# Constant products in TensorE's waits, an earlier square root, an early Gelu and a moved piece step in a MetaFormer block

## The chip, the cores and the metric

The kernel runs on one core of a Trainium2 chip. The metric is the device time of one execution in microseconds (us). A core has five engines that work side by side and wait for each other by semaphores: TensorE (PE in the profile, its weight loads PEld), VectorE (DVE), ScalarE (ACT), GpSimd (POOL) and SyncE (SP, which here only issues DMAs). TensorE writes to PSUM, eight banks of 128 x 512 f32; the others read it from there.

## The reference

The input x has 4 time steps, 32 images, 49 tokens and 128 channels, 6272 tokens in all. Two residual blocks follow each other.

```python
x = x + conv_ref(ln_c(x))             # spiking attention
t = t + ffn_ref(ln_t(t))              # mixture of experts, on the 6272 tokens

# conv_ref: lif() runs along the time steps: h = v + (x - v) * sigmoid(w);
#           spike = h >= 1;  v = h * (1 - spike)
q, k, v = (lif(xf @ W.T, w_lif) for each of Wq, Wk, Wv)       # 8 heads of 16 channels
y = lif(einsum(einsum(q, k) * 16 ** -0.5, v), wa)
out = lif(y @ Wp.T + bp, wp)

# ffn_ref, 8 experts, hidden size 512, the two best experts of each token
gate = softmax(xt @ Wg);  topv, topi = top_k(gate, 2);  topv /= sum(topv) + 1e-6
out = sum over e of (gelu(xt @ W1[e] + b1[e]) @ W2[e] + b2[e]) * scores[:, e]
```

The norms are layer norms over the 128 channels. Spikes are zeros and ones; all else is f32.

## The kernel before

The 6272 tokens are 49 tiles of 128 rows. The first residual block runs in **slots**: slot -1 prepares, slots 0 to 15 each bring one block of 8 images (392 tokens) through the projections, slots 16 to 20 drain. In each slot every engine has its own program written out in order; nothing is scheduled at run time but by semaphores. In a slot VectorE makes 8 steps of the leaky neurons for query, key, value and output projection together (lines 1456, 1468, 1478 of the profile), and between them, at the *points* 0 to 23, three to a step, whatever is due there: statistics and residuals of a norm group (`norm_stage`), gating of a group (`gate_stage`), and from slot 16 on a *piece step*. TensorE turns spikes (`turn_kv`, line 1587), multiplies keys with values (`key_value`, 1597) and with queries (`query`, 1606), makes the projections (`ring_item`, 1557 to 1571), turns finished output spikes back to rows (`turn_out`, 1619) and counts tokens for each expert (`count_before`, 1665). ScalarE copies results from PSUM to SBUF (`copy_item`, `copy_kvt`, `mask_kv`, `copy_y`), takes the square root of each norm group (`spread`, 675) and writes the normalised rows (`normalise`, 688).

The mixture of experts runs in 56 **pieces** of 256 rows, all of one expert. GpSimd scatters normalised rows by expert into HBM (`scatter`, 646); SyncE fetches them by piece; TensorE turns a piece (`turn_piece`, 1683), multiplies it with W1 (`up`, 1696, in full f32 for the first 12 pieces, later as three products, 1704 to 1706) and its Gelu with W2 (`down`, 1720). ScalarE makes the Gelu (`gelu`, 790); VectorE adds the bias (`add_b2`, 1264) into rows that GpSimd scatters by token (`send`, 631). Pieces 0 to 10 are already worked on in slots 16 to 19; the table `STEP_AT` says at which slot and point VectorE takes which piece step. Step k (`next_piece(k - 1)`) computes the target rows of piece k + 1 and adds the bias of piece k - 1, for which it waits for down(k - 1). TensorE's down(k) in turn waits until the bias of piece k - 1 has been added, as there is one bank for it.

In the first norm, VectorE takes the statistics of tiles 0 to 3, then of tiles 4 to 6; ScalarE takes a square root for each part (lines 805 and 675). The reciprocal behind the second root (line 1174), three normalised tiles and one small copy stand in VectorE's program ahead of its first step in slot 0. TensorE's first work is the turning of the four weights (1534), which it begins when they have landed and the constants are written; it then turns the normalised tiles (1557).

ScalarE loads a table with ACT_TABLE_LOAD where its function changes between Exp, Sqrt and Gelu; copies go with any of them here. `res_added` counts the residuals of norm 2 that have been added, five of them in slots 6 to 15; the sixth group (g = 5) has its residual in slot 17, at point 1 (`RESIDUAL_AT`).

## Time and profile before

| what | us |
|---|---|
| three runs | 449.96, 657.5, 452.06 |
| their median | 452.06 |
| the profiled execution | 450.26 |
| its span, from the first to the last instruction | 448.3 |
| busy in the span: PE, DVE, ACT, POOL | 334.5, 349.5, 287.8, 236.4 |
| share of the chain that ended last: PE, DVE, ACT, DMA | 49%, 34%, 6%, 4% |

The shares of the busy time are means over two parts with different engines in front, so the table is read together with the stretches and the order of time below. In a timeline, a row is a run of like instructions of one engine: its start and length in us from the span's start, then engine, line, operation, the tile written and those read, the shape and the count; in brackets stands how long the engine sat idle before it, and what ended that. A PE row's length holds the drain of its last instruction, so rows that follow each other can overlap. The granted clock is given as a share of full speed: 1.00 is 2.4 GHz, 0.50 is 1.2 GHz.

### The profile page before, as it was taken

The page shows a single profiled execution, that of the slowest core. Times are in us where ns is not written, and L with a number is a line of the kernel's source. Part 1 is how long each engine was busy: PE and PEld are TensorE (multiplying, and loading weights), DVE is VectorE, ACT ScalarE, POOL GpSimd, SP SyncE. Part 2 cuts the span into 40 slices and gives each one's busy share as a digit, 9 for nine tenths or more (in the row PEclk, how much of TensorE's full clock was granted, in tenths as well). Part 3 has the DMA queues.
Part 4 walks back from the last instruction along what each step waited for, and adds up shares of the span by engine and source line. Part 5 has one row for each costly group of instructions (what it writes and reads, how often), then busy time and mean ns, then how long its engine had stood idle before and what let it go on. Part 6 is the DMA issues. An engine that isn't in the chain of part 4 may idle for free.

```text
span 448.3 us, 9973 instructions
## 1 busy us (share of the span) xinstructions
PE 334.5 (75%) x2586; PEld 278.4 (62%) x2586; DVE 349.5 (78%) x1415; ACT 287.8 (64%) x689; POOL 236.4 (53%) x239
## 2 busy tenths in 40 slices
PE   2765768757367556354589998999999999999870
PEld 2442435424144334223379888999999899999870
DVE  5799999999999979999846566887555655589881
ACT  3576676667575584654577578666656566689761
POOL 6000000028378418665465677777777777756551
PEclk9978867667588856765589999999999999999995
DMA  5931111102221323425545433533333333926853
GB/s 147 293 111 29 18 20 18 20 22 61 49 49 39 56 62 61 124 87 156 137 131 150 137 94 108 154 88 89 91 87 86 86 86 95 327 75 188 261 154 106
DMA packets 63974, 46.52 MB, mean 104 GB/s; under 512 B 29345, under 2 KB 57033, under 8 KB 63920
## 3 DMA queue, kind: packets, MB, share of 16 engines
q1 hardware_dynamic: 55760, 32.00, 27.9%
q0 software_dynamic: 6720, 12.97, 9.4%
q10 hardware_dynamic: 1440, 0.94, 0.8%
q8 instruction: 22, 0.36, 0.4%
q14 instruction: 32, 0.26, 0.2%
HBM read 25.24 MB, written 19.91 MB: 101 GB/s over the span
## 4 chain that ended last, share of the span: by engine, by line
PE 49%; DVE 34%; ACT 6%; DMA 4%; issue 4%; DVEq 1%; POOL 0%; ACTq 0%; POOLq 0%; SPq 0%
PE PS L1720 20%; DVE U L1478 6%; DVE H_all L1456 6%; DVE VV L1468 5%; PE PS L1696 5%; PE PS L1704 5%; PE PS L1706 4%; PE PS L1705 4%; DVE stats L919 3%; PE PS L1566 3%; PE PS L1683 3%; ACT XN L688 2%; DMA rows_in<-by_expert 2%; DVE spikes L1490 2%; PE PS L1557 2%
## 5 line engine op out<-in xcount | busy, mean ns | idle before, releaser
L646 POOL DMA_INDIRECT by_expert<-XG,place x98 | 109.4, 1117 | 152.7 <-DVE place L1080 124.7
L631 POOL DMA_INDIRECT by_token<-osp,target x112 | 120.0, 1071 | 49.1 <-issue 48.2
L790 ACT ACTIVATE hid<-PS,b1c 128x256 f32<-128x256 f32 x224 | 89.1, 476 | 40.9 <-PE PS L1706 38.1
L1720 PE MATMUL PS<-W_s,hid 128*128 x896 | 109.1, 275 | 1.5 <-DVE osp L1264 1.5
L1720 PEld LDWEIGHTS PS<-W_s,hid 128*128 128x128 f32 x896 | 105.6, 192 | 2.4 <-issue 1.9
L1566 PE MATMUL PS<-xT,wT 128*128 128x392 f32 (+1 forms) x102 | 58.7, 704 | 1.4 <-ACT xT L699 1.4
L1264 DVE TENSOR_TENSOR osp<-PS,b2b 128x256 f32<-128x256 f32 x56 | 23.7, 423 | 45.0 <-PE PS L1720 44.3
L1704 PE MATMUL PS<-rows_high,w_high 128*128 128x256 f32 x176 | 53.4, 303 | 3.6 <-DVE rows_low L1248 2.5
L1468 DVE SCALAR_TENSOR_TENSOR VV<-H_all 128x98 f32<-128x98 f32 (+3 forms) x200 | 52.6, 282 | 1.2
L1706 PE MATMUL PS<-rows_high,w_low 128*128 128x256 f32 x176 | 49.6, 282 | 0.0
L1705 PE MATMUL PS<-rows_low,w_high 128*128 128x256 f32 x176 | 49.5, 281 | 0.0
L1456 DVE TENSOR_TENSOR H_all<-U,H_all 128x98 f32<-128x98 f32 (+3 forms) x176 | 47.5, 292 | 1.9 <-ACT H_all L709 1.1
L1478 DVE TENSOR_TENSOR U<-VV,OM 128x98 f32<-128x98 f32 (+3 forms) x176 | 47.5, 292 | 0.7
L718 ACT ACTIVATE KVT<-PS 128x1024 bf16<-128x1024 bf16 x16 | 16.4, 1024 | 38.6 <-PE PS L1587 38.6
L1704 PEld LDWEIGHTS PS<-rows_high,w_high 128*128 128x128 f32 x176 | 33.4, 189 | 4.6 <-DVE rows_low L1248 3.0
L731 ACT ACTIVATE KV<-PS,mask 128x128 bf16<-128x128 f32 x128 | 34.8, 383 | 1.4 <-PE PS L1597 1.4
L712 ACT ACTIVATE H_all<-PS,sg 128x392 f32<-128x392 f32 (+1 forms) x51 | 28.4, 594 | 11.0 <-PE PS L1566 10.9
L1705 PEld LDWEIGHTS PS<-rows_low,w_high 128*128 128x128 f32 x176 | 33.4, 190 | 0.0
L1706 PEld LDWEIGHTS PS<-rows_high,w_low 128*128 128x128 f32 x176 | 33.3, 189 | 0.0
L1566 PEld LDWEIGHTS PS<-xT,wT 128*128 128x128 f32 x102 | 24.5, 278 | 11.8 <-issue 5.7
L781 ACT ACTIVATE w_high<-xT 128x512 fp32r x44 | 27.8, 631 | 5.8 <-issue 2.7
L1236 DVE TENSOR_TENSOR w_low<-xT,w_high 128x512 fp32r<-128x512 f32 x44 | 30.0, 683 | 0.4 <-ACT w_high L781 0.4
(201 smaller groups left out, 562.4 us busy)
## 6 DMA issues: line engine op xcount, KB each, us to landing
rows_in<-by_expert SPq DMA_DIRECT2D x54, 130.0 KB
H_all<-by_token SPq DMA_DIRECT2D x4, 896.0 KB, 7.0
H_all<-in_L_ffn_W SPq DMA_DIRECT2D x12, 256.0 KB, 3.0
X<-in_x SPq DMA_DIRECT2D x6, 448.0 KB, 6.5
out<-X SPq DMA_DIRECT2D x6, 448.0 KB
xT<-in_L_ffn_W SPq DMA_DIRECT2D x4, 512.0 KB
by_token<-osp,target POOLq DMA_INDIRECT x112, 2.6
xT<-by_token SPq DMA_DIRECT2D x2, 896.0 KB, 11.2
```

The lines of the kernel that those rows point to most:

```text
L631: pool.indirect_dma_start(by_token, bass.IndirectOffsetOnAxis(ap=target[b][:, a:a + 1], axis=0), rows_out[b][:, a, :], None, bounds_check= ...
L646: pool.indirect_dma_start(by_expert, bass.IndirectOffsetOnAxis(ap=place[g % SENDING][:, k, r:r + 1], axis=0), XG[g % SENDING][:, r, :], No ...
L731: m = nc.scalar.activation(dst, src, ACT.Copy, scale=mask[:, head, 0:1])
L790: nc.scalar.activation(hid[b][:, hb, :], PS[:, UP_BANK + hb, 0:ROWS], ACT.Gelu, bias=b1c[:, bass.ds(e * HB + hb, 1)]).then_inc(gelu_done, 1)
L1456: added.append(do(v.tensor_tensor(h[:, part, st, :], U[:, part, :], h[:, part, st, :], ALU.add)))
L1468: cleared.append(do(v.scalar_tensor_tensor(VV[:, part, :], h[:, part, st, :], 1.0, h[:, part, st, :], ALU.is_lt, ALU.mult)))
L1478: mark = do(v.tensor_tensor(U[:, part, :], VV[:, part, :], OM[:, part, :], ALU.mult))
L1566: pe.matmul(bank[:, 0:n1 - n0], wT[:, w, :], xT[:, n0:n1], start=True, stop=True).then_inc(ring_done, 1)
L1704: pe.matmul(PS[:, UP_BANK + hb, 0:ROWS], high, rows, start=True, stop=False)
L1705: pe.matmul(PS[:, UP_BANK + hb, 0:ROWS], high, rows_l, start=False, stop=False)
L1706: pe.matmul(PS[:, UP_BANK + hb, 0:ROWS], low, rows, start=False, stop=True).then_inc(up_done, 1)
L1720: m = pe.matmul(PS[:, down_bank(j), a * 128:a * 128 + 128], hid[b % 2][:, hb, a * 128:a * 128 + 128], w2_rows[:, bass.ds(first * HB * C + ...
```

## The change

Five edits, all in the order or number of instructions.

1. TensorE multiplies the constant `ones` with itself, 16 times as soon as `ones` is written and 4 times after the first small product, into a bank that nobody reads then (`stay_busy`).
2. It multiplies a constant matrix with the split output weights, 8 times at the end of slot 15, and 2, 3 and 5 times in slot 16 (`stay_busy_late`), into the same bank, after a wait for the fifth residual.
3. The second square root of the first norm moves in ScalarE's program, from behind three copies of slot -1 to ahead of them and ahead of the wait for the decay factors.
4. ScalarE makes one Gelu of a single column at the end of slot 15, into a tile that nobody reads.
5. Piece step 1 moves from slot 17, point 4, to slot 17, point 0.

```diff
--- before.py
+++ after.py
@@ -106,7 +106,7 @@
     assert R * 4 <= FINISHED[0] and R * 6 <= FINISHED[1] and LAST == 6
     assert GATE_CUTS[-2] == R * LAST and R + 2 <= GR + 1
 
-    STEP_AT = {(16, 20): 0, (17, 4): 1, (17, 10): 2, (17, 16): 3, (17, 22): 4, (18, 6): 5, (18, 14): 6, (18, 22): 7,
+    STEP_AT = {(16, 20): 0, (17, 0): 1, (17, 10): 2, (17, 16): 3, (17, 22): 4, (18, 6): 5, (18, 14): 6, (18, 22): 7,
                (19, 8): 8, (19, 15): 9, (19, 21): 10}
     PRODUCTS_IN = {16: [0, 1], 17: [2, 3, 4], 18: [5, 6, 7], 19: [8, 9, 10]}
     WHOLE = max(STEP_AT.values()) + 2
@@ -313,6 +313,7 @@
         target = [sb(f"target{i}", [128, HALVES], I32) for i in range(OUTS)]
         lneps1 = sb("lneps1", [128, 1])
         lneps2 = sb("lneps2", [128, 1])
+        unread = sb("unread", [128, 1])
         filled_at = sb("filled_at", [128, CLASSES, E])
         seg_upto = sb("seg_upto", [128, SEGS, SEGS])
         seg_step = sb("seg_step", [128, CLASSES, E])
@@ -812,10 +813,10 @@
                 for it in ring[slot][0][:1]:
                     copy_item(it)
                 if slot < 0:
+                    spread(0, 0)
                     act.wait_ge(sg_ready, 1)
                     for it in ring[slot][0][1:4]:
                         copy_item(it)
-                    spread(0, 0)
                 if 1 <= slot <= BLOCKS:
                     mask_kv(slot - 1)
                 for it in ring[slot][0][1 if slot >= 0 else 4:]:
@@ -843,6 +844,7 @@
                     copy_item(it)
                 if slot == BLOCKS - 1:
                     fetch_first()
+                    nc.scalar.activation(unread[:], lneps1[:], ACT.Gelu)
                 for k in products[2:] if slot > BLOCKS else products[1:]:
                     piece_on_act(k)
 
@@ -1528,12 +1530,28 @@
 
         @block.tensor
         def _(pe):
+
+            def stay_busy(n):
+
+                for _ in range(n):
+                    pe.matmul(PS[:, OUT_BANK, 0:128], ones[:], ones[:], start=True, stop=True)
+
+            def stay_busy_late(n):
+
+                pe.wait_ge(res_added, sum(at < BLOCKS for at in norm2_slot.values()))
+                for _ in range(n):
+                    pe.matmul(PS[:, OUT_BANK, 0:3 * C], identb[:], wpT[:].rearrange("p a c -> p (a c)"), start=True,
+                              stop=True)
+
+            pe.wait_ge(pools, 1)
+            stay_busy(16)
             pe.wait_ge(consts, NCONST)
             pe.wait_ge(w_in, 16 * 6)
             for i in range(4):
                 m = pe.transpose(PS[:, 0, i * 128:i * 128 + 128], wrow[:, i, :], identf[:])
             m.then_inc(w_turned, 1)
             pe.matmul(PS[:, GATE_BANK, 0:E], ones[:], Wg_s[:], start=True, stop=True).then_inc(wg_summed, 1)
+            stay_busy(4)
             pe.wait_ge(w_ready, 1)
 
             def ring_item(item):
@@ -1741,8 +1759,12 @@
                 for phase, g in norms(slot):
                     if phase:
                         turn_out(g)
+                if slot == BLOCKS:
+                    stay_busy_late(2)
                 if 1 <= slot <= BLOCKS:
                     turn_kv(slot - 1)
+                if slot == BLOCKS:
+                    stay_busy_late(3)
                 first = 1 if slot >= 0 else len(ring[slot][0])
                 for it in ring[slot][0][:first]:
                     ring_item(it)
@@ -1754,6 +1776,7 @@
                         piece_products(k)
                 elif products:
                     turn_piece(0, 0, 0)
+                    stay_busy_late(5)
                 if slot == B1_SLOT:
                     pe.wait_ge(ffn_in, 16 * 3)
                     pe.wait_ge(share1_ready, sum(at < B1_SLOT for at in share1_slot.values()))
@@ -1773,6 +1796,8 @@
                     ring_item(it)
                 for k in products[-1:]:
                     piece_products(k)
+                if slot == BLOCKS - 1:
+                    stay_busy_late(8)
                 for g in gate_group(slot, 0):
                     count_before(g)
             for k in range(max(STEP_AT.values()) + 1, PIECES - AHEAD + 1):
```

**The start, on TensorE.** `ones` is a constant, `wrow` the weights, XN the normalised rows, xT their transposes. Before:

```order
L1534 MATMUL PS<-identf,wrow 128x128 x4
L1536 MATMUL PS<-Wg_s,ones 128x8
L1557 MATMUL PS<-identf,XN 128x128 x4
L1566 MATMUL PS<-xT,wT 128x196 x6
L1557 MATMUL PS<-identf,XN 128x128 x3
L1566 MATMUL PS<-xT,wT 128x392 x3
```

and now:

```order
L1537 MATMUL PS<-ones 128x128 x16
L1551 MATMUL PS<-identf,wrow 128x128 x4
L1553 MATMUL PS<-Wg_s,ones 128x8
L1537 MATMUL PS<-ones 128x128 x4
L1575 MATMUL PS<-identf,XN 128x128 x4
L1584 MATMUL PS<-xT,wT 128x196 x6
L1575 MATMUL PS<-identf,XN 128x128 x3
L1584 MATMUL PS<-xT,wT 128x392 x3
```

Sixteen products stand ahead of the weights' transposes and four ahead of the first transposes of XN. On ScalarE at the same place the second row of `ln` of the norm (the square root, its input and output are both in `ln`) stood between two groups of three copies:

```order
L808 ACTIVATE wT<-PS 128x512
L699 ACTIVATE xT<-PS 128x512
L712 ACTIVATE H_all<-PS,sg 128x196 x3
L675 ACTIVATE ln<-ln,lneps 128x3
L712 ACTIVATE H_all<-PS,sg 128x196 x3
L699 ACTIVATE xT<-PS 128x384
```

and now it stands ahead of all six, which follow as one group:

```order
L809 ACTIVATE wT<-PS 128x512
L700 ACTIVATE xT<-PS 128x512
L676 ACTIVATE ln<-ln,lneps 128x3
L713 ACTIVATE H_all<-PS,sg 128x196 x6
L700 ACTIVATE xT<-PS 128x384
L713 ACTIVATE H_all<-PS,sg 128x392 x3
```

**The end of slot 15 and slot 16.** On TensorE the new products are those of wpT with identb; eight of them stand right behind the last projection of slot 15, ahead of the count. From the last row of that count to the projection of slot 16 (osp and ysp are output spikes, KVT the turned keys and values, rows_in a fetched piece, H_all holds piece 0 and its W1), before:

```order
L1668 MATMUL PS<-chosen,all_ones 128x8
L1587 MATMUL PS<-identb,spikes 128x128 x8
L1597 MATMUL PS<-KVT 128x128 x8
L1683 MATMUL PS<-identf,rows_in 128x128 x2
L1606 MATMUL PS<-spikes,KV 128x49 x8
L1683 MATMUL PS<-identf,rows_in 128x128 x2
L1696 MATMUL PS<-H_all 128x256 x4
L1571 MATMUL PS<-ysp,wpT 128x392 x3
```

and now:

```order
L1686 MATMUL PS<-chosen,all_ones 128x8
L1543 MATMUL PS<-wpT,identb 128x384 x2
L1605 MATMUL PS<-identb,spikes 128x128 x8
L1543 MATMUL PS<-wpT,identb 128x384 x3
L1615 MATMUL PS<-KVT 128x128 x8
L1701 MATMUL PS<-identf,rows_in 128x128 x2
L1543 MATMUL PS<-wpT,identb 128x384 x5
L1624 MATMUL PS<-spikes,KV 128x49 x8
L1701 MATMUL PS<-identf,rows_in 128x128 x2
L1714 MATMUL PS<-H_all 128x256 x4
L1589 MATMUL PS<-ysp,wpT 128x392 x3
```

Two stand ahead of the turning of the spikes, three behind it, and five between the turning of piece 0 and the products with the queries. On ScalarE the table load and the one-column Gelu come behind the second fetch of rows at the end of slot 15 and ahead of the copy of KVT in slot 16:

```order
L763 TENSOR_LOAD piece_start
L763 ISA x2
L764 ISA
L764 DMA rows_in<-by_expert 128x260
L847 ACT_TABLE_LOAD
L847 ACTIVATE unread<-lneps 128x1
L719 ACTIVATE KVT<-PS 128x1024
L732 ACTIVATE KV<-PS,mask 128x2x4x16 x8
```

**Slot 17, on VectorE.** X is the residual stream, `target` the rows to scatter to, osp here the buffer of finished pieces. From the first membrane row of the slot, before:

```order
L1468 SCALAR_TENSOR_TENSOR VV<-H_all 128x49
L985 TENSOR_TENSOR X<-PS,X 128x768
L919 BN_STATS stats<-X 128x6 x2
L1459 SCALAR_TENSOR_TENSOR H_all<-VV,osg,H_all 128x49
L919 BN_STATS stats<-X 128x6 x2
L1468 SCALAR_TENSOR_TENSOR VV<-H_all 128x49
L919 BN_STATS stats<-X 128x6 x2
L1228 TENSOR_LOAD piece_expert
L1228 ISA x2
L1256 SCALAR_TENSOR_TENSOR target<-rows_in,piece_rank 128x2
L1264 ISA
L1264 TENSOR_TENSOR osp<-PS,b2b 128x256
```

and now, from the leak row ahead of that:

```order
L1461 SCALAR_TENSOR_TENSOR H_all<-VV,osg,H_all 128x49
L1230 TENSOR_LOAD piece_expert
L1230 ISA x2
L1258 SCALAR_TENSOR_TENSOR target<-rows_in,piece_rank 128x2
L1266 ISA
L1266 TENSOR_TENSOR osp<-PS,b2b 128x256
L1470 SCALAR_TENSOR_TENSOR VV<-H_all 128x49
L987 TENSOR_TENSOR X<-PS,X 128x768
L921 BN_STATS stats<-X 128x6 x2
L1461 SCALAR_TENSOR_TENSOR H_all<-VV,osg,H_all 128x49
```

The target and the bias add of piece 0 (the row that writes osp) stand ahead of the residual (the row that writes X), where they stood behind six rows of statistics.

## Rows read from the trace of the kernel before

**Rows 1.** By stretch: busy us of PE, PEld, DVE, ACT, POOL (xcount), granted clock, DMA.

```profile
core 0 of [0], span 448.3 us
...
15.00:222.00 207.00, 123.46 (x861) 75.45 (x859) 197.66 (x920) 130.73 (x324) 74.75 (x64) 0.71 0.29 70
213.20:220.00 6.80, 2.65 (x25) 1.71 (x25) 6.43 (x31) 3.56 (x10) 2.08 (x2) 0.50 0.66 155
220.00:226.80 6.80, 5.73 (x22) 4.01 (x23) 2.35 (x9) 5.00 (x12) 5.04 (x6) 0.50 0.38 90
226.80:233.60 6.80, 6.14 (x43) 5.36 (x41) 3.03 (x12) 4.74 (x12) 4.80 (x5) 0.99 0.55 144
```

**Rows 2.** Timeline of PE, 210 to 238: start, us, line, tiles, xcount [idle <-releaser].

```profile
210.99 1.14 PE L1571 MATMUL PS<-ysp,wpT 128*128 128x392 bf16 x3 [2.43 <-DVE ysp L952]
214.85 0.23 PE L1665 MATMUL PS<-chosen,before 128*128 128x56 bf16 x1 [2.73 <-DVE chosen L1048]
...
220.95 0.51 PE L1606 MATMUL PS<-spikes,KV 128*128 128x49 bf16 x8 [1.65 <-ACT KV L731]
...
222.10 3.75 PE L1696 MATMUL PS<-H_all 128*128 128x256 f32 x8
...
226.97 1.89 PE L1696 MATMUL PS<-H_all 128*128 128x256 f32 x8
228.70 1.95 PE L1720 MATMUL PS<-W_s,hid 128*128 x16
230.48 0.50 PE L1619 MATMUL PS<-identb,osp 128*128 128x128 bf16 x6
...
234.44 2.05 PE L1720 MATMUL PS<-W_s,hid 128*128 x16 [1.51 <-DVE osp L1264]
```

**Rows 3.** Timeline of all engines, 0 to 16.

```profile
0.81 0.20 POOL L574 MEMSET ones<- 128x128 f32 x1 [0.29 <-POOLq L1798]
...
6.57 1.09 PE L1534 MATMUL PS<-identf,wrow 128*128 128x128 f32 x4 [6.57 <-DMA wrow<-in_L_conv_Wp]
...
8.72 1.12 PE L1557 MATMUL PS<-identf,XN 128*128 128x128 f32 x4 [0.84 <-DVE XN L1145]
...
10.37 0.16 DVE L912 SCALAR_TENSOR_TENSOR ln<-ln 128x3 f32<-128x3 f32 x1
...
10.52 4.81 PE L1566 MATMUL PS<-xT,wT 128*128 128x196 f32 x12 [0.69 <-ACT xT L699]
...
13.18 0.42 ACT L712 ACTIVATE H_all<-PS,sg 128x196 f32<-128x196 f32 x1 [0.52 <-PE PS L1566]
...
13.82 0.18 DVE L1174 RECIPROCAL ln<-ln 128x3 f32<-128x3 f32 x1 [3.29 <-ACT ln L675]
...
15.01 0.32 DVE L1456 TENSOR_TENSOR H_all<-U,H_all 128x147 f32<-128x147 f32 x1
```

**Rows 4.** PE by shape, 6 to 19: busy us, mean ns of one | idle before.

```profile
L1566 PE MATMUL PS<-xT,wT 128*128 128x196 f32 x12 | 4.8, 574 | 0.7 <-ACT xT L699 0.7
L1566 PE MATMUL PS<-xT,wT 128*128 128x392 f32 x6 | 2.5, 522 | 0.7 <-ACT xT L699 0.7
```

**Rows 5.** Timeline of ACT, 211 to 242.

```profile
216.99 1.02 ACT L718 ACTIVATE KVT<-PS 128x1024 bf16<-128x1024 bf16 x1 [2.54 <-PE PS L1587]
...
223.49 1.28 ACT L790 ACT_TABLE_LOAD   x1 [1.00 <-PE PS L1696]
224.79 1.67 ACT L790 ACTIVATE hid<-PS,b1c 128x256 f32<-128x256 f32 x4
...
237.17 0.30 ACT L675 ACTIVATE ln<-ln,lneps 128x6 f32<-128x6 f32 x1 [2.33 <-DVE ln L912]
```

**Rows 6.** Timeline of DVE, 221.5 to 238.

```profile
231.02 0.96 DVE L985 TENSOR_TENSOR X<-PS,X 128x768 f32<-128x768 bf16 x1 [2.92 <-PE PS L1619]
...
233.86 0.42 DVE L1264 TENSOR_TENSOR osp<-PS,b2b 128x256 f32<-128x256 f32 x1 [0.17 <-issue]
...
236.64 0.42 DVE L1264 TENSOR_TENSOR osp<-PS,b2b 128x256 f32<-128x256 f32 x1 [0.65 <-PE PS L1720]
```

## The prediction

> **What bounds the kernel now.** I read the stretches by engine first, then the order of time in the two places that the change touches, then the mean durations there. The profiled span is 448.3 us [rows 1]; the execution itself took 450.26, so 1.96 lie around the span. From 15 to 222 us VectorE is busy 197.66 of 207 us [rows 1]: whatever starts its slots earlier ends them earlier, and what TensorE does there matters little. From about 222 us on TensorE is the bound: 6.14 of 6.80 us busy in the stretch from 226.8 [rows 1], and so on to the end. Its granted clock is 0.50 of full speed (1.2 GHz) from 213.2 to 226.8 and 0.99 (2.4 GHz) after it [rows 1]. The reader is to see that the last 5 us of low clock lie on TensorE's own work: four up-products of piece 0, eight instructions, take 3.75 us at 222.10, the same eight of piece 1 take 1.89 at 226.97 [rows 2].
>
> At the start VectorE sits idle 3.29 us until the square root of the last three tiles, at 13.82, and starts slot 0 at 15.01 [rows 3]. That root stands in ScalarE's queue behind three copies of query, key and value, the third of which starts at 13.18, though its input was done at 10.37 + 0.16 = 10.53. Here TensorE is slow too: twelve products of 196 columns last 574 ns on average, six of 392 columns behind them 522 [rows 4]. Twice the columns in no more time: the dozen, from 10.52 to 15.33, ran at the low level, and the clock rose near its end.
>
> **The fill at the start (16 and 4 products of ones).** A 128x128 product in f32 is two instructions. Sixteen of such shape stand between 228.70 and 230.48 [rows 2], 0.111 us each at full clock, 0.222 at the low one. The ones are written by about 1.0 us, and TensorE has nothing of its own until the weights land at 6.57 [rows 3]. So 32 instructions end between 1.0 + 3.6 = 4.6 (all full) and 1.0 + 7.1 = 8.1 (all low). Both rises of this trace that I looked at came in the course of unbroken work (from 10.52, near 15.2; from 222.10, near 226.8). So I take a rise in the course of the fills too, two thirds of them at the low level: 21 instructions to 5.7, eleven at 0.111 to 6.9. The four weight transposes at full clock take half of their 1.09, the product behind them about 0.2, four more fills 8 x 0.111 = 0.9: 8.5, still ahead of the first normalised tiles, which VectorE gives at 8.72 in either kernel. Cost on the path nothing; the cover is the wait for XN.
>
> **The square root ahead of the copies.** The transposes of XN at full clock end by 9.4, not 9.84 (8.72 + 1.12); the copy that fills the 0.69 idle before 10.52 ends near 10.0. ScalarE then waits for 10.53, and the root (0.30 at 237.17 [rows 5]) is done at 10.85. From the root to slot 0 VectorE needs 15.01 - 13.82 = 1.19, so 12.1. Queued behind the waiting root are the six copies. The first starts at 10.87; two banks serve them, and a product pair at full clock takes about 0.6 (half of 4.81 / 6, and the drain), so the third copy ends near 10.87 + 0.42 + 0.06 + 0.60 + 0.42 = 12.4. Slot 0 starts at 12.5 and not 15.01: **2.5 us**, which VectorE's unbroken row of slots hands on. Bounds: if the clock is low again at 8.72, the third copy still ends at 13.60 and 1.3 are left; if it never rises, XN's transposes start at 8.1 + 1.09 + 0.4 + 1.8 = 11.4, 2.7 late, and slot 0 starts 2.7 - 1.3 = 1.4 later than now. At best VectorE alone limits: 3.0.
>
> **The fills in slots 15 and 16 (8, 2, 3 and 5 products of 384 columns), and the Gelu.** The row nearest in shape is three products of 392 columns in 1.14 us at 210.99 [rows 2], 0.38 each with the drain, at the low clock. Eight behind that row end at 212.13 + 2.7 to 3.0, where the next own work waits for VectorE until 214.85: up to 0.3 late. The two and the three lie in the wait for the spikes and in the 1.02 us copy at 216.99 [rows 5]. The five come ahead of the query product at 220.95, where TensorE sits idle 1.65 us for ScalarE [rows 2]: 1.9 at the low level, up to 0.25 late. That is the whole price, 0.55 at most, and at full clock nothing. With them TensorE has work from 210.99 to 222 almost without a break, as it had ahead of both rises above. I take the clock as up before 222.10.
>
> Then the eight up-products take 1.89, so 224.0. The Gelus of piece 0 need a table, loaded from 223.49 to 224.77, and start at 224.79 [rows 5]. With the table already in, the first can start at 222.8, and the last ends 0.47 after the last product, at 224.5. Up(1) waits for all four Gelus: 224.5 against 226.97, **2.5 us**. Each half alone gives less: without the table the Gelus would end at 222.8 + 1.28 + 1.67 = 225.8; with the table and a low clock TensorE would get there at 226.97 as now. The new Gelu stands in ScalarE's queue ahead of the copy at 216.99, behind 2.54 us of idle time [rows 5]: 1.28 + 0.3 fit, with some 0.9 left. In the trace the Gelu stands 0.02 us behind the end of its load. The Trainium skill (ScalarE: Activation LUTs, "What ACT_TABLE_LOAD costs") counts about 2.66 us for a switch, 1.28 of load and 1.38 of drain; by that the copy at 216.99 would come about 0.5 late, and the sum would be 444.3.
>
> **The piece step ahead of the residual.** Down(1) waits 1.51 us, until 234.44, for the bias add of piece 0, which VectorE does at 233.86 to 234.28, behind the residual at 231.02 and its statistics [rows 2, 6]. Moved to point 0, the add waits there for down(0), which ends about 230.65, and is done near 231.1, while up(2) runs until 232.93: the wait goes, **1.5 us**. Behind the waiting add stand the leak step and the residual; the residual starts about 0.3 later than TensorE would allow, and gets it back, as the step (at least 0.42 + 0.17) no longer lies behind it. No DMA is issued by the step; POOL's and SP's order is the same.
>
> **Sum.** 450.26 - 2.5 - 2.5 - 1.5 = **443.8 us**, against the profiled execution. Of the three runs shown, 449.96 and 452.06 lie around that one and 452.06 is the median; 657.5 is far off and says nothing here.
>
> **Rivals.**
> The clock is not up at 222.10. For it: between 212.1 and 222 the fills are parted by transposes and short waits, and once at full speed they last half as long, so that the clock can fall again before the up-products. Against it: work from 210.99 on. Then the middle gains only the 1.5 of the bias add: 450.26 - 4.0 = 446.3. Chance 0.18.
>
> The bias add's 1.5 is given back. TensorE is 4.0 us ahead in slot 17; ScalarE's next root, at 237.17, waits 2.33 us for VectorE [rows 5], and the Gelus of piece 3 stand behind it. VectorE's part: residual 2.2 earlier, at least 0.6 of step less, 0.65 of wait at 236.64 gone [rows 6]: 3.4 at least. Up to 0.6 is lost there, more if slot 18 does the same: about 445.3. Chance 0.10.
>
> Table switches hold ScalarE 1.4 us longer than their rows show: 444.3, as above. The rows speak against it: 0.03.
>
> The fills run at the low level and are longer than their waits (the other side). Start: 1.4 later, as worked out. Slots 15 and 16: eighteen fills at 0.53 (no overlap at all) and not 0.33 add 3.6 us, of which some 0.6 find room: 3.0 later. Less 1.5 of the bias add: 450.26 + 1.4 + 3.0 - 1.5 = 453.2. It decides itself at whether the first fill still runs at 8.7 us. Chance 0.04.
>
> More gain: a start that VectorE alone limits (3.0) and a part of its 9 us of gaps between 15 and 222 falling out with other clock phases, 441.5 or less: 0.03. The forecast keeps 0.62, with a range of its own from 442 to 446.
>
> **Numbers.** The range reaches from 441.5 (the forecast less the 0.5 of the best start and about 1.8, which is how far the two near runs lie apart) to 448.5 (the first rival, and the same 1.8 above it, with 0.4 of fills). 2% is 9 us, about what a measurement of this kernel can tell from no change. The forecast is 6.5 us, 1.4%: within 2% has 0.80, faster 0.16 (the last case, and the forecast beside a slow measurement of the kernel before, as 2% below 452.06 is 443.0), slower 0.04.
>
> **What would show it.** Right: instructions of ones from about 1 us, ending before 7.5; VectorE's first step of slot 0 near 12.5; a granted clock near 1.00 where the up-products of piece 0 run, about 219.5 on the new time axis, and these in 1.9; no table load ahead of the first four Gelus; no wait of down(1) for the bias add; the residual of slot 17 about 4.7 us earlier than 231.02. Wrong: slot 0 at 13.7 or later; 0.50 at piece 0; a wait of TensorE in slots 17 to 19 for hid or for rows that was not there; a sum of VectorE's waits up to slot 16 that grows by what the start gained.

## The result: 1.4% faster

| | before | changed |
|---|---|---|
| median, same chip | 451.69 us of 6 (451.31 without the 657.5) | 444.44 us of 6 (444.13 to 446.2) |
| the profiled execution | 450.26 | 444.13 |
| its span | 448.3 | 442.2 |

The ratio of the means is 0.986, 95% interval 0.9839 to 0.9881: faster, though by less than 2%. A single execution now and then takes about 655 us (657.5 of the kernel before, 656.45 of the kernel with step 1 alone, none of the twelve of the changed kernel), and the ratios leave these out.

The changed kernel's start, from its timeline by engine (start and length in us, line, tiles, count, idle time before and what ended it):

```profile
1.07 6.15 PE L1537 MATMUL PS<-ones 128*128 128x128 f32 x32 [1.07 <-POOL ones L575]
7.05 0.60 PE L1551 MATMUL PS<-identf,wrow 128*128 128x128 f32 x4
8.72 0.66 PE L1575 MATMUL PS<-identf,XN 128*128 128x128 f32 x4
10.57 0.30 ACT L676 ACTIVATE ln<-ln,lneps 128x3 f32<-128x3 f32 x1 [0.56 <-DVE ln L914]
12.41 0.32 DVE L1458 TENSOR_TENSOR H_all<-U,H_all 128x147 f32<-128x147 f32 x1 [0.35 <-ACT H_all L713]
```

and its products by shape, from 6 to 19 us (busy time, mean ns of one, idle time before):

```profile
L1584 PE MATMUL PS<-xT,wT 128*128 128x196 f32 x12 | 2.8, 355 | 1.1 <-ACT xT L700 0.7 <-ACT H_all L713 0.4
```

The dozen products of 196 columns last 355 ns each and not 574 [rows 4]: the ones have brought the clock up ahead of them. The first XN is turned at 8.72, as before [rows 3], so the fill costs nothing, although it delays the weights from 6.57 to 7.05. The root is done at 10.87 and VectorE's first step stands at 12.41 instead of 15.01.

Slots 15 to 17, TensorE's timeline (the rows of H_all are up(0), up(1), up(3), up(4), up(5) and up(6), the products of those pieces with W1; the row of W_s is down(1)):

```profile
209.26 2.76 PE L1543 MATMUL PS<-wpT,identb 128*128 128x384 bf16 x8
216.01 0.98 PE L1543 MATMUL PS<-wpT,identb 128*128 128x384 bf16 x5
219.08 1.97 PE L1714 MATMUL PS<-H_all 128*128 128x256 f32 x8 [0.23 <-issue]
221.76 1.97 PE L1714 MATMUL PS<-H_all 128*128 128x256 f32 x8
227.63 1.95 PE L1738 MATMUL PS<-W_s,hid 128*128 x16
230.28 1.89 PE L1714 MATMUL PS<-H_all 128*128 128x256 f32 x8
234.88 1.97 PE L1714 MATMUL PS<-H_all 128*128 128x256 f32 x8 [0.20 <-issue]
239.46 1.97 PE L1714 MATMUL PS<-H_all 128*128 128x256 f32 x8 [0.40 <-issue]
243.27 1.89 PE L1714 MATMUL PS<-H_all 128*128 128x256 f32 x8
```

ScalarE's:

```profile
212.28 1.28 ACT L847 ACT_TABLE_LOAD   x1 [0.49 <-issue]
213.57 0.20 ACT L847 ACTIVATE unread<-lneps 128x1 f32<-128x1 f32 x1
214.33 1.02 ACT L719 ACTIVATE KVT<-PS 128x1024 bf16<-128x1024 bf16 x1 [0.55 <-PE PS L1605]
219.99 1.67 ACT L791 ACTIVATE hid<-PS,b1c 128x256 f32<-128x256 f32 x4 [0.51 <-PE PS L1714]
230.88 0.30 ACT L676 ACTIVATE ln<-ln,lneps 128x6 f32<-128x6 f32 x1 [1.18 <-DVE ln L914]
231.91 1.28 ACT L791 ACT_TABLE_LOAD   x1
233.21 1.57 ACT L791 ACTIVATE hid<-PS,b1c 128x256 f32<-128x256 f32 x4
```

and the stretches (busy us of PE, PEld, DVE, ACT, POOL, granted clock, DMA):

```profile
205.00:212.20 7.20, 4.22 (x20) 1.86 (x20) 7.05 (x38) 4.00 (x11) 1.93 (x2) 0.50 0.29 49
212.20:219.00 6.80, 4.91 (x45) 2.76 (x45) 5.74 (x26) 5.46 (x13) 3.28 (x3) 0.86 0.61 164
219.00:225.80 6.80, 6.72 (x45) 5.87 (x46) 2.00 (x8) 4.69 (x11) 5.12 (x6) 1.00 0.39 96
```

A mean of 0.86 over 6.8 us puts the rise at about 214.1 (0.28 of the stretch at half speed), five us ahead of piece 0. Its eight up-products (219.08) last 1.97 and not 3.75 [rows 2]; no table load stands between the first of them and its Gelus (219.99), where 1.28 us stood [rows 5]; down(1), at 227.63, has lost its wait of 1.51. The two "issue" waits, ahead of up(4) at 234.88 and up(5) at 239.46, come back below. In the kernel before, up(3) and up(6) stood here:

```profile
237.19 1.89 PE L1696 MATMUL PS<-H_all 128*128 128x256 f32 x8
249.55 1.89 PE L1696 MATMUL PS<-H_all 128*128 128x256 f32 x8
```

To see where the time went, the span is cut at five rows that every kernel has: VectorE's first step of slot 0, its spikes of slot 15 (at 215.09 before, 212.43 now), TensorE's projection in slot 15 (4.10 us ahead of those spikes in all the traces, so that the second and third stretches overlap by 4.10), up(1) and up(6):

| us | before | changed | change |
|---|---|---|---|
| to slot 0 | 15.01 | 12.41 | -2.60 |
| slot 0 to the spikes of slot 15 | 200.08 | 200.02 | -0.06 |
| projection of slot 15 to up(1) | 15.98 | 13.43 | -2.55 |
| up(1) to up(6) | 22.58 | 21.51 | -1.07 |
| up(6) to the end | 198.73 | 198.91 | +0.18 |
| the span, and the sum of the changes | 448.28 | 442.18 | -6.10 |

### The profile page after: what moved, and what is told of

Its sections match the earlier page's. It is cut to its first block, busy times and chain, and to the rows that moved or that the text cites. A ratio compares the mean times of both kernels' runs of the same rounds, so it can differ in the third digit from the quotient of the medians.

```text
span 442.2 us, 10090 instructions
## 1 busy us (share of the span) xinstructions
PE 339.2 (77%) x2644; PEld 282.8 (64%) x2644; DVE 349.0 (79%) x1415; ACT 287.7 (65%) x690; POOL 236.8 (54%) x239
## 4 chain that ended last, share of the span: by engine, by line
PE 45%; DVE 36%; DMA 7%; ACT 5%; issue 4%; DVEq 1%; POOL 0%; ACTq 0%; POOLq 0%; SPq 0%
PE PS L1738 19%; DVE U L1480 7%; DVE H_all L1458 7%; DVE VV L1470 6%; PE PS L1714 5%; PE PS L1722 4%; PE PS L1723 4%; PE PS L1724 4%; DVE stats L921 3%; PE PS L1701 2%; DMA rows_in<-by_expert 2%; DMA H_all<-by_token 2%; ACT XN L689 2%; PE PS L1584 2%; DVE spikes L1492 2%
## 5 line engine op out<-in xcount | busy, mean ns | idle before, releaser
L1584 PE MATMUL PS<-xT,wT 128*128 128x392 f32 (+1 forms) x102 | 55.8, 669 | 1.8 <-ACT xT L700 1.4
L1584 PEld LDWEIGHTS PS<-xT,wT 128*128 128x128 f32 x102 | 22.8, 260 | 11.5 <-issue 5.6
## 6 DMA issues: line engine op xcount, KB each, us to landing
X<-in_x SPq DMA_DIRECT2D x6, 448.0 KB, 6.6
out<-X SPq DMA_DIRECT2D x6, 448.0 KB
```

The lines of the kernel that those rows point to most:

```text
L1584: pe.matmul(bank[:, 0:n1 - n0], wT[:, w, :], xT[:, n0:n1], start=True, stop=True).then_inc(ring_done, 1)
```

## The experiments

The theory: three gains at three places, none of which depends on the others; the first two are made by two edits each. At the start the three copies and the root each lead to slot 0, so each edit alone gives about half. In slot 16 products and table load are in one chain, and the two edits need each other. In slot 17 the bias add gives TensorE 1.5 to 1.8 us, of which ScalarE takes some back. The rivals: one edit of a pair carries all of it; a gain is lost again elsewhere; the first execution was a lucky one.

All runs together. The columns are the table's stretches, from each run's profiled execution; "F" is the rest to the end. The last columns are the median of all executions and the ratio of the means to the kernel before, run on the same chip beside it. Its medians there were 450.50 (beside the first four rows), 450.59 (beside late products and Gelu and the last three rows) and 450.72 (beside the rest).

| kernel | slot 0 | slots 0 to 15 | to up(1) | up(1) to up(6) | F | span | median | ratio, interval |
|---|---|---|---|---|---|---|---|---|
| ones at the start alone | 13.89 | 200.41 | 15.58 | 22.66 | 198.18 | 446.6 | 449.01 | 0.9972, 0.9952 to 0.9992 |
| root alone | 13.69 | 201.44 | 16.07 | 22.65 | 198.25 | 448.0 | 449.31 | 0.9975, 0.9957 to 0.9992 |
| late products alone | 15.00 | 200.84 | 14.50 | 22.65 | 200.35 | 449.2 | 450.90 | 1.0003, 0.9988 to 1.0018 |
| early Gelu alone | 15.00 | 201.43 | 15.00 | 22.65 | 198.43 | 448.4 | 449.99 | 0.9981, 0.9967 to 0.9996 |
| late products and Gelu | 15.00 | 200.32 | 13.43 | 22.72 | 197.63 | 445.0 | 447.45 | 0.9942, 0.992 to 0.9963 |
| step 1 alone | - | - | - | - | - | - | 450.2 | 0.9977, 0.9955 to 1.0 |
| changed, again | 12.39 | 201.46 | 13.02 | 21.43 | 198.25 | 442.5 | 443.71 | 0.9843, 0.98 to 0.9886 |
| changed, step 1 back | 12.42 | 200.29 | 13.43 | 22.74 | 198.27 | 443.1 | 445.23 | 0.9868, 0.9832 to 0.9904 |
| changed, step 2 later | 12.41 | 201.26 | 13.02 | 20.65 | 197.24 | 440.5 | 443.22 | 0.9834, 0.9798 to 0.987 |
| the same, and a gather held | 12.39 | 200.23 | 13.10 | 20.63 | 198.16 | 440.4 | 442.45 | 0.9825, 0.9804 to 0.9847 |
| late products, a gather held | 14.99 | 200.20 | 14.21 | 22.66 | 198.51 | 446.5 | 449.04 | 0.996, 0.994 to 0.9981 |
| changed, twice the products | 16.53 | 201.31 | 13.69 | 21.43 | 198.72 | 447.6 | 449.45 | 0.9977, 0.9958 to 0.9995 |

**The two halves of the start.** First the ones alone:

```diff
+            pe.wait_ge(pools, 1)
+            stay_busy(16)
...
+            stay_busy(4)
```

> The kernel before, with the products of ones at the start alone; the square root stays behind the three copies. Theory (two chains meet at slot 0, and each of the two edits shortens one of them): at full clock the third copy ends near 12.1 us, the root behind it is done near 12.35, and VectorE needs 1.19 from there: slot 0 starts near 13.55 instead of 15.01, and the whole gains 1.4 to 1.5 us. Rival (the clock alone gives the start its gain): slot 0 near 12.4 as in the changed kernel, 2.6 us. Rival (the root's place alone gives it): slot 0 stays at 15.0, nothing.

Then the root alone:

```diff
                 if slot < 0:
+                    spread(0, 0)
                     act.wait_ge(sg_ready, 1)
                     for it in ring[slot][0][1:4]:
                         copy_item(it)
-                    spread(0, 0)
```

> The kernel before, with the square root ahead of the three copies and no products of ones. Theory (two chains): the products stay at the low level, the third copy still ends near 13.60 us, and slot 0 starts right behind it, near 13.65 instead of 15.01: a gain of 1.3 to 1.4 us, with the first copies of the group not before 11.65 as in the kernel before. Rival (the root's place alone gives the whole): slot 0 near 12.4, 2.6 us. Rival (the clock alone): no gain.

With the ones alone (ScalarE, then VectorE):

```profile
12.07 0.42 ACT L712 ACTIVATE H_all<-PS,sg 128x196 f32<-128x196 f32 x1 [0.37 <-PE PS L1575]
12.39 0.29 ACT L675 ACTIVATE ln<-ln,lneps 128x3 f32<-128x3 f32 x1
13.89 0.32 DVE L1456 TENSOR_TENSOR H_all<-U,H_all 128x147 f32<-128x147 f32 x1
```

With the root alone:

```profile
10.56 0.30 ACT L675 ACTIVATE ln<-ln,lneps 128x3 f32<-128x3 f32 x1
13.17 0.42 ACT L712 ACTIVATE H_all<-PS,sg 128x196 f32<-128x196 f32 x1 [0.52 <-PE PS L1566]
13.69 0.31 DVE L1456 TENSOR_TENSOR H_all<-U,H_all 128x147 f32<-128x147 f32 x1 [1.66 <-ACT H_all L712]
```

Two chains, each with its own end: the root behind the fast third copy brings slot 0 to 13.89 (0.3 later than expected, as the root began at 12.39 and not at 12.05), the third copy at the low clock to 13.69. Together they give 12.41. The gains of 1.12 and 1.32 add to nearly the 2.60, as in the kernel before the two delays stood behind each other, a root behind a late copy. Both rivals fall. The medians, 1.49 and 1.19 us under the kernel before, fit that.

**The two halves of slot 16.** The products alone, the Gelu alone, and both:

```diff
...
+                if slot == BLOCKS - 1:
+                    stay_busy_late(8)
...
                     fetch_first()
+                    nc.scalar.activation(unread[:], lneps1[:], ACT.Gelu)
```

> The kernel before, with the products in slots 15 and 16 alone, no early Gelu. Theory: the eight up-products of piece 0 last 1.9 us and not 3.75, and start 0.3 to 0.4 earlier; but the table load of 1.28 us lies behind the first of them, so the Gelus end about 1.28 later than they could, and up(1) starts near 225.4 instead of 226.97: a gain of 1.3 to 1.6 us. Rival (the clock alone is the limit): up(1) near 224.4, 2.5 us. Rival (the table alone is the limit): nothing.

> The kernel before, with the one-column Gelu at the end of slot 15 alone. Theory: the table is in before piece 0, but the up-products still take 3.75 us at the low clock and TensorE goes from them through the projection and the turn of piece 2 without a gap, so up(1) starts at 226.97 as before, within 0.1, and the time is the same within 0.3 us. Rival (the table load is on the path by itself): up(1) 1.28 earlier, near 225.7.

> The kernel before, with the products in slots 15 and 16 and the early Gelu, the start and slot 17 as they were. Theory (the two halves need each other): from the projection of slot 15 to up(1) 13.4 us as in the changed kernel, against 15.98 before, 14.51 with the products alone and 15.00 with the Gelu alone (an execution whose clock rose within piece 0); 2.5 us at that place, and about 2 in the median, since slots 0 to 15 and the late transfers scatter by 1 to 2 us. Rival (additive halves that each fall short): 14.0 or more there. Rival (given back in the late transfers, as with the products alone): 13.4 there and no gain in the median.

The products alone, TensorE and ScalarE:

```profile
222.40 1.97 PE L1703 MATMUL PS<-H_all 128*128 128x256 f32 x8 [0.23 <-issue]
226.24 1.97 PE L1703 MATMUL PS<-H_all 128*128 128x256 f32 x8 [1.16 <-issue]
223.27 1.28 ACT L790 ACT_TABLE_LOAD   x1 [0.47 <-PE PS L1703]
224.57 1.57 ACT L790 ACTIVATE hid<-PS,b1c 128x256 f32<-128x256 f32 x4
```

The table load now stands in TensorE's way: TensorE sits idle 1.16 us ahead of up(1), which it did not before. Of 2.55 the products alone give 1.48 (15.98 to 14.50), as expected. With the Gelu alone the stretch was 15.00, which looks like a gain of 1, but its clock rose by chance inside piece 0:

```profile
223.40:225.90 2.50, 2.46 (x6) 2.05 (x7) 1.37 (x5) 1.13 (x3) 1.89 (x3) 0.50 0.49 93
225.90:227.30 1.40, 1.40 (x9) 0.87 (x8) 0.00 (x0) 1.19 (x4) 1.10 (x2) 1.00 0.24 83
```

The two kernels without Gelu and late products, the first two of the table, have 15.58 and 16.07 there, so this execution is 0.6 to 1.1 shorter than those, more than the nothing expected and less than the rival's 1.28. Part of that is the clock and not the Gelu. An estimate of the Gelu's own share: the first Gelu of piece 0 started at 224.86 here and the last ended at 227.22; with a load of 1.28 at 224.86 and 1.67 for four Gelus the end would have been 227.81, 0.6 later. The median is 0.5 us under the kernel before. How much a usual execution has isn't settled. Both together: 13.43, the changed kernel's value to the hundredth, and a median 3.1 us lower. So the pair is worth 2.55 at its place.

That the products raise the clock, and not the luck of one execution, all the profiles show: from the projection to up(1) the mean granted clock is 0.50 to 0.55 in the four without late products (the kernel before, ones, root, Gelu) and 0.78 to 0.89 in the nine with them.

**Where the products' gain went.** The products alone gained 1.48 at up(1), and nothing in the median. Their last stretch, F, was 200.35 us, 1.4 longer than the longest other. TensorE and VectorE there, the fifth gather of token rows (KB, us from issue to landing), and the stretches around:

```profile
H_all<-by_token SPq DMA_DIRECT2D x1, 896.0 KB, 8.1
425.26 0.36 PE L1711 MATMUL PS<-rows_high,w_high 128*128 128x256 f32 x1 [2.49 <-ACT hid L790]
430.41 0.42 DVE L1264 TENSOR_TENSOR osp<-PS,b2b 128x256 f32<-128x256 f32 x1 [2.18 <-PE PS L1727]
```

```profile
422.00:425.00 3.00, 0.77 (x7) 0.54 (x6) 2.39 (x7) 2.61 (x8) 0.75 (x1) 1.00 1.13 349
425.00:427.00 2.00, 1.74 (x9) 1.77 (x10) 2.00 (x8) 2.00 (x7) 0.77 (x1) 0.64 0.23 66
427.00:429.00 2.00, 2.00 (x12) 2.00 (x11) 1.23 (x3) 1.68 (x6) 1.45 (x2) 0.50 0.02 3
429.00:431.00 2.00, 2.00 (x19) 2.00 (x19) 0.59 (x3) 0.86 (x4) 0.00 (x0) 1.00 0.01 1
```

TensorE waits 2.49 us for a Gelu that stands behind the weighing of the fifth group of token rows, which waits for its gather from HBM; then the granted clock falls to 0.50, and the next piece runs at half speed: 5.15 us from its first product to its bias add (425.26 to 430.41). I took the gather's length, 8.1 us beside the sixth, for the cause, and held the sixth back:

```diff
             gather(4)
+            sp.wait_ge(shares_in[4], 16)
             gather(5)
```

> The kernel with the products in slots 15 and 16 alone, and SyncE holding the sixth gather of token rows until the fifth has landed. Theory (the gain of 1.47 us at up(1) was lost near the end, where ScalarE waits for the fifth gather, which took 8.1 us beside the sixth): the fifth lands in 5.5 us or less, ScalarE's wait ahead of its first weighing shrinks from 3.63 to 1 or less, and the median falls by 1.5 to 2.5 us against the kernel without the hold. Rival (the fifth gather is slow for what it shares with the scatters and the stores, not with the sixth): it still takes 7 us or more and the time stays. Rival (the sixth then comes late): ScalarE waits at the sixth instead, and the time stays.

The issues of its transfers from 405 to 420 us (KB each, median us to landing), then its timeline, then its stretches:

```profile
H_all<-by_token SPq DMA_DIRECT2D x1, 896.0 KB, 7.8
```

```profile
421.78 1.28 ACT L855 ACTIVATE H_all<-H_all,score 128x128 f32<-128x128 f32 x4 [3.33 <-DMA H_all<-by_token]
424.64 0.36 PE L1712 MATMUL PS<-rows_high,w_high 128*128 128x256 f32 x1 [2.18 <-ACT hid L791]
428.24 0.42 DVE L1265 TENSOR_TENSOR osp<-PS,b2b 128x256 f32<-128x256 f32 x1 [0.90 <-PE PS L1728]
```

```profile
425.00:427.00 2.00, 2.00 (x19) 2.00 (x19) 2.00 (x7) 2.00 (x8) 1.37 (x2) 1.00 1.03 323
```

The theory of the gather falls: without the sixth beside it, it still took 7.8 us, and ScalarE still waited 3.33 (3.63 without the hold). The two stores that stand behind the sixth in SyncE's order came later too, at 422.18 and not at 415.70, so these two are not the cause either; the scatters and the store ahead of the gather were not tested. Yet the clock stayed up behind a wait of 2.18, the same way took 3.60 us (424.64 to 428.24), F was 198.51, and the median came out 1.55 under the kernel before (interval of the ratio 0.994 to 0.9981), where the products alone were 0.40 above it. The expected 1.5 to 2.5 us between the two medians came out, but not for the reason given. So in the one execution of the products alone that was profiled the gain was lost to the low clock behind that wait. That it is so in most of that kernel's executions is possible from the two medians, but not shown, nor that the hold is what kept the clock up; and why the gather takes 6 to 8 us stays open.

**Step 1.** Alone, and taken out of the changed kernel, whose edit is this:

```diff
-    STEP_AT = {(16, 20): 0, (17, 0): 1, (17, 10): 2, ...
+    STEP_AT = {(16, 20): 0, (17, 4): 1, (17, 10): 2, ...
```

> The kernel before, with piece step 1 at slot 17, point 0, alone. Theory: down(1) no longer waits; TensorE's wait of 1.51 us ahead of it goes, and up(3) follows down(1) without a gap, so up(3) starts 10.1 to 10.2 us after up(0)'s neighbour up(1) (10.22 before) less 1.5: 8.6 to 8.8. ScalarE's root of slot 17 comes 1.2 to 1.4 earlier, nothing is given back, and the whole gains 1.3 to 1.5 us. Rival (given back on ScalarE, as in the changed kernel, where up(4) and up(5) start 0.37 and 0.25 us less early than up(3)): 0.8 to 0.9.

> The changed kernel, with piece step 1 back at slot 17, point 4. Theory: TensorE waits 1.5 us again ahead of down(1), and the 0.63 that ScalarE takes back at up(4) and up(5) goes too: median 0.9 to 1.0 us above the changed kernel. Rival (the step is worth its full wait): 1.5 to 1.6 above. Rival (the wait is covered by something later): none.

Alone it has no trace that can be laid beside the others. Its ratio, 0.9977, makes 1.0 us, and the interval, 0 to 2, holds both theory and rival. Taken back out, TensorE's wait is there again:

```profile
229.59 2.05 PE L1738 MATMUL PS<-W_s,hid 128*128 x16 [1.50 <-DVE osp L1266]
```

up(3) comes 10.29 behind up(1) and not 8.53, but up(6) 22.74 and not 21.43 to 21.51: of 1.76 us about 1.25 are left. The medians of this kernel and of the changed one run beside it differ by 1.5, the figure of the rival by which the step is worth its full wait, and not by the 0.9 to 1.0 expected. With six executions each, spread over 2.8 and 4.5 us, they can't tell 1.25 from 1.5; the trace, in which part of the gain is lost between up(3) and up(6), is the better evidence.

**The changed kernel again.**

> The changed kernel again, unaltered, with more executions, as the measure for the two runs that differ from it by one edit. Theory: median 444.4 within 0.5 us. In a second profiled execution the start is the same (slot 0 at 12.4 within 0.1), since the products of ones set in at the same place each time; what lies between slot 0 and the spikes of slot 15 (200.0 us in the first) may differ, as it does between executions of the kernel before (200.1 to 201.4 in four profiles). Rival (the first execution was a lucky one): 201 us or more there and a median near 445.5.

Slot 0 stands at 12.39. The slots behind it took 201.46 this time, the rival's figure, so the first execution was at the fast end there; the whole, 444.38, is only 0.25 longer, as up(1) came 0.41 sooner behind the projection (13.02) and F was 0.66 shorter. The median, 443.71, is a little lower than expected. The thirteen profiles spread over 200.0 to 201.5 there, whatever was edited, and the kernel before stood near the lower end too: its profile and the first one of the change can be compared, but a difference of 1 us between two others in that stretch says nothing.

**What ScalarE takes back.**

```diff
-    STEP_AT = {(16, 20): 0, (17, 0): 1, (17, 10): 2, ...
+    STEP_AT = {(16, 20): 0, (17, 0): 1, (17, 11): 2, ...
```

> The changed kernel, with piece step 2 at slot 17, point 11 and not 10, so that the last two small steps of the norm (the variance and what stands behind it) come ahead of it on VectorE. Theory (in the changed kernel ScalarE's root of slot 17 is late by the 0.9 us that step 2 stands ahead of its input, and so are the table load, the Gelus of piece 3 and up(4), which waits for the last of these): the root starts near 230.0 and not 230.88 on the scale of that profile, Gelu(3) 0.6 to 0.9 earlier, up(4) directly behind the turn of its neighbour, without the wait of 0.20, up(5) without its 0.40; 0.6 us gained. Rival (the waits of 0.20 and 0.40 are TensorE's own register loads): nothing gained. Rival (the bias add of piece 1 comes too late for down(2) in its new place): down(2) waits 0.3 or more, and the time is the same or longer.

ScalarE and TensorE with it, where up(1) started at 222.58 (221.76 in the changed kernel's first trace):

```profile
230.78 0.30 ACT L676 ACTIVATE ln<-ln,lneps 128x6 f32<-128x6 f32 x1 [0.25 <-DVE ln L914]
233.17 1.57 ACT L791 ACTIVATE hid<-PS,b1c 128x256 f32<-128x256 f32 x4
235.34 1.89 PE L1714 MATMUL PS<-H_all 128*128 128x256 f32 x8
239.42 1.97 PE L1714 MATMUL PS<-H_all 128*128 128x256 f32 x8
```

The root comes 8.20 us behind up(1) and not 9.12, the Gelus of piece 3 10.59 and not 11.45; both "issue" waits are gone, and up(6) stands 20.65 behind up(1) instead of 21.43 to 21.51. Down(2) had no wait, so that rival falls too. So those waits were for ScalarE's Gelus, which stood behind a table load and the root, which waited for a piece step that VectorE did ahead of the root's input: 0.8 us, a little more than expected. The median, 443.22, is the lowest so far, though half a microsecond under the changed kernel's is less than six executions can tell.

**That and the held gather.**

> The changed kernel with step 2 of slot 17 at point 11 and the same hold of the sixth gather. Theory: 0.8 us from the step, as in its own run, and 1 to 1.5 from the hold, as ScalarE's wait ahead of the weighing of the fifth group is 1.96 to 2.11 us in the changed kernels: median near 442. Rival (the hold gives nothing): 443.2.

20.63 again, and a median of 442.45. The hold gave nothing in the trace: F is 198.16, against 197.24 without it. This kernel and the last are both ahead of the changed one in their medians (ratios 0.9825 and 0.9834, against 0.9843), but the intervals overlap; the 0.8 us of the step is the part that is shown.

**Twice the products.**

```diff
-            stay_busy(16)
+            stay_busy(32)
...
-                    stay_busy_late(8)
+                    stay_busy_late(16)
```

> The changed kernel with twice the constant products everywhere: 32 and 8 at the start, 16, 4, 6 and 10 in slots 15 and 16. Theory (products beyond the wait that hides them cost their full time): at the start 64 instructions end near 10.6 us, the 16 behind the weights near 13, XN is turned 4.3 late and slot 0 starts near 16.7 instead of 12.4; in slot 15 the count comes 2 to 2.5 later, so that the spikes of slot 15 are turned 2 to 3 later, and up(0) comes about 9.5 behind the spikes and not 6.65: 6 to 7 us longer in all, near 451. Rival (the row beside it still hides most): slot 0 before 14, and less than 2 us longer in all.

```profile
1.07 9.55 PE L1537 MATMUL PS<-ones 128*128 128x128 f32 x64 [1.07 <-POOL ones L575]
16.53 0.31 DVE L1458 TENSOR_TENSOR H_all<-U,H_all 128x147 f32<-128x147 f32 x1 [1.03 <-ACT H_all L713]
214.67 4.03 PE L1543 MATMUL PS<-wpT,identb 128*128 128x384 bf16 x16
223.75 0.37 PE L1624 MATMUL PS<-spikes,KV 128*128 128x49 bf16 x8 [0.27 <-ACT KV L732]
```

At the start the cover is used up: 32 more instructions cost 4.12 us, slot 0 at 16.53, as expected. In slots 15 and 16 it is not: the sixteen took 4.03 and not the 5.5 that is twice the 2.76 of eight, as the clock rose among them; the products with the queries still waited 0.27 us for ScalarE, so all that went into that wait was free. up(1) came 13.69 behind the projection, 0.3 to 0.7 later than with half as many. There the theory was wrong and the rival's reason right: the wait beside them still hides most. The whole is 5.0 to 5.7 us slower than the changed kernel, of which 4.12 is the start; the theory had 6 to 7, the rival less than 2.

## Why the prediction was right, and where it was not

The forecast was 443.8 us, in a range of 441.5 to 448.5; the median is 444.44 and the profiled execution 444.13. Term by term:

- **The start, 2.5 us:** 2.60. Slot 0 was to stand at 12.5 and stands at 12.41. The ones end at 7.22 (1.07 + 6.15), forecast 6.9; the four more fit ahead of the first XN, which is turned at 8.72 as before. That VectorE's row of slots hands the gain on held between the two profiles that were compared (-0.06), but it isn't a rule for each execution: the stretch itself differs by 1.4 us from one to the next.
- **Clock and table, 2.5 us:** 2.55. The clock was up five us ahead of piece 0, and ahead of it in every other profile with the late products as well. That the term came out to 0.05 is in part luck: 0.36 of it lies ahead of piece 0, which starts 10.75 behind the projection and not 11.11, and the prediction counted nothing there; from there to up(1) 2.19 are gained and not 2.5, as the Gelus end 2.58 behind the first product and not 2.4. That each half alone gives less came true for the products (1.48, forecast about 1.2); the Gelu alone was to give nothing, and the one profile of it was 0.6 to 1.1 shorter, in an execution whose clock rose inside piece 0, a case that the prediction left out. Behind the early Gelu 0.9 us of ScalarE's idle time were to be left; 0.55 are. The Trainium skill (ScalarE: Activation LUTs, "What ACT_TABLE_LOAD costs") counts a drain of 1.38 us on top of a load of 1.28; here the load at 212.28 is over at 213.56 and the Gelu starts at 213.57, and the copy behind it, at 214.33, waits for TensorE. The trace has the load and not the drain, and that rival's 444.3 lies too close to the result to be told apart by the time alone.
- **The bias add, 1.5 us:** this is the step that missed. The wait went, and up(3) gained 1.70 (10.23 to 8.53 behind up(1)). But the forecast let all of it pass to the end, and 0.63 of the 1.70 is gone by up(6), 1.07 left. The prediction had the place and the size of this loss in a rival, at a chance of 0.10: TensorE 4.0 us ahead, VectorE 3.4, up to 0.6 lost at ScalarE's root and the Gelus of piece 3. Less the 2.66 by which the spikes of slot 15 came earlier, up(3) came 4.25 earlier (237.19 to 230.28) and the root 3.63 (237.17 to 230.88). So VectorE's part was sized about rightly; the sum put at nothing a loss that the same numbers gave. The rival's total of 445.3, with the whole 1.5 lost, did not come. One of the signs of being wrong showed: TensorE waited for hid, 0.20 ahead of up(4), where it had not waited before. What held the root back is piece step 2 ahead of its input, and behind the root stand a table load of 1.28 and the Gelus. The run with step 2 later shows it: 0.8 us come back.
- **The rest, 0:** +0.18 from up(6) to the end, within a spread of 197.2 to 198.9 of the kernels without the fall of the clock.

So 6.5 forecast stands against 6.1 measured in the two profiles, and 6.9 between the medians without the 657.5. The rival with fills longer than their waits gave eighteen late products at the low level 3.0 us. No run met its condition: the eight of slot 15 took 2.76 at the low level, 0.35 each and not the 0.53 that it used, and the clock rose soon behind them; in the doubled kernel eighteen more cost 0.3 to 0.7.

## What to carry to other kernels

When two edits serve one wait, cost the chains apart and take the later end: each alone here gave half at the start, and in slot 16 the table load waited behind the clock's gain. A moved step frees the engine that waited; then follow the next engine in the chain to the place where it must also be early, since that is where a third of the moved step's gain was lost. And compare stretches between rows that both traces have, since a difference of 1 us in a stretch that varies by as much from one execution to the next is not evidence.

## What the runs showed of the hardware

- The same instructions meet another clock in each execution. In the kernels with all the late products and the early Gelu the stretch from the projection to up(1) is 13.02, 13.02, 13.10, 13.43, 13.43 and 13.43 us for the same work, at a mean granted clock of 0.89, 0.87, 0.80, 0.78, 0.78 and 0.78; the first and one of the last are two executions of the changed kernel. The Trainium skill (TensorE: Matmul & The Clock Gate, Part 1) says that the point of the rise differs between runs of one kernel, as the monitor behind it doesn't start with the kernel; these traces agree that it differs (0.89 and 0.78 in the changed kernel) and don't show why. Slots 0 to 15 take 200.0 to 201.5; that the clock is behind this as well isn't shown.
- The clock can fall in the middle of a busy stretch: behind a wait of 2.49 us at 425 the granted clock was 0.50 for most of the piece that followed, at a cost of 1.55 us (5.15 and 3.60); behind one of 2.18 at the same place in another kernel it stayed at 1.00. Two executions don't give a limit.
- A table load and its first use stand 0.01 us apart (212.28 + 1.28, and 213.57).
- The fifth gather of 896 KB takes 7.8 us without the sixth beside it, and with it 8.1 in the kernel with the late products alone and 6.2 in the changed kernel, so the company of the sixth is not what makes it slow.
